# Transformer layer with routed experts: wait order and the source of the last chunks' transposed rows

## The edit

It makes seven edits. On ACT the copy of the second chunk's x into its high part goes behind the first square and the first copy of the values. The bound's arithmetic on DVE, its broadcast matmul on PE and its write on ACT go ahead of the steps that belong to the last set's norms. On POOL the second half of the last pair's division goes ahead of the first low part of the shared weights. The transposed high and low parts of chunks 2 and 3 are written to a scratch tensor in HBM (four transfers of 1 MB) once made, with the first load of expert weights waiting until they are out. They are read back by four transfers, gated on expert tiles 37, 39, 41 and 43 being through the down product. The second transposes, with their copies and subtractions, go. The token tiles whose expert results DVE adds beside each shared unit are divided differently.

```diff
 # project_qkv, scalar
-        split_x(1)                       # was behind split_w(2)
...
                 if i == LAST:
                     make_norm(n)
+                    act.wait_ge(top_done, 3)
+                    act.wait_ge(k_blank, 2)
+                    write_bound(lambda out, src: nc.scalar.activation(out, src, ACT.Copy), 0, 1)
                 if i >= 1:
                     make_high(i - 1)
...
+                if i == 0:
+                    split_x(1)
...
-        act.wait_ge(top_done, 3)
-        act.wait_ge(k_blank, 2)
-        write_bound(lambda out, src: nc.scalar.activation(out, src, ACT.Copy), 0, 1)
 # project_qkv, vector
         nc.vector.tensor_reduce(k_one[:], v_ps[0:1, 0:KV_HEADS], AX.X, ALU.min).then_inc(top_least, 1)
+        dve.wait_ge(top_turned, 2)
+        nc.vector.tensor_scalar(less_one[:], v_ps[:, P:P + 1], 1.0, None, ALU.subtract).then_inc(top_done, 1)
+        dve.wait_ge(top_done, 1)
+        for z, row in enumerate(BOUND_ROWS):
+            half = slice(64 * z, 64 * z + 64)
+            nc.vector.tensor_scalar(bound[half, :], less_one[half, :], ident[half, row:row + 1], 1.0, ALU.mult, ALU.add
+                                    ).then_inc(top_done, 1)
         multiply_half(LAST, 0)
         dve.wait_ge(normed, CHUNKS)
...
         nc.vector.tensor_reduce(least_row[0:96, :], least[0:96, :], AX.X, ALU.min).then_inc(top_least, 1)
-        (the same seven lines)
 # project_qkv, tensor
-        norms(CHUNKS - 1, 2)
         pe.wait_ge(top_least, 4)
         nc.tensor.matmul(v_ps[:, P:P + 1], all_ones[0:1, :], k_one[:], start=True, stop=True).then_inc(top_turned, 1)
+        norms(CHUNKS - 1, 2)
 # transform, sync
+            for n in range(HALF_CHUNKS, CHUNKS):
+                sp.wait_ge(turned_low, (n + 1) * TILES)
+                for part, src in enumerate((t_hi[n], t_lo[n])):
+                    sp.dma_start(l_s[n - HALF_CHUNKS, part].rearrange("p (k t) -> p k t", k=KC), src.bitcast(F32)).then_inc(late_out, DMA)
             sp.wait_ge(logit_made, CHUNKS)
+            sp.wait_ge(late_out, 2 * HALF_CHUNKS * DMA)
             load_experts(0)
...
             load_experts(2)
+            for j in range(2 * HALF_CHUNKS):
+                n, part = divmod(j, 2)
+                sp.wait_ge(e_downed, LATE_FROM + 2 * j)      # LATE_FROM was 38, is 37
+                sp.dma_start((late_hi, late_lo)[part][n][:].bitcast(F32), l_s[n, part].rearrange("p (k t) -> p k t", k=KC)
+                             ).then_inc(late_in, DMA)
 # transform, gpsimd
-            shared_low(0)
             divide_last(1)
+            shared_low(0)
             shared_low(1)
 # transform, scalar: the copy late_ps -> late_hi goes; vector: the subtraction into late_lo goes
-            WEIGHED_BESIDE = [(), (0, 1), (2, 3, 4), (5, 6), (7, 8), (9, 10, 11), (12, 13, 14), (15,)]
+            WEIGHED_BESIDE = [(), (0, 1), (2, 3, 4), (5, 6, 7), (8, 9), (10, 11, 12), (13, 14, 15), ()]
 # transform, tensor
-                    pe.wait_ge(late_low, LATE_TURNS)
+                    pe.wait_ge(late_in, 2 * HALF_CHUNKS * DMA)
...
-                if LATE_FROM <= tile < LATE_FROM + LATE_TURNS:
-                    turn_late(tile - LATE_FROM)
```

More of the change, by code:

```diff
@@ L334, in vector @@
         nc.vector.tensor_reduce(k_one[:], v_ps[0:1, 0:KV_HEADS], AX.X, ALU.min).then_inc(top_least, 1)
[L335 to L340, removed]
         dve.wait_ge(top_turned, 2)
@@ L349, in vector @@
                                     ).then_inc(top_done, 1)
+        multiply_half(LAST, 0)
+        dve.wait_ge(normed, CHUNKS)
+        nc.vector.tensor_reduce(least[0:96, CHUNKS - 1:CHUNKS], norm[0:96, :], AX.X, ALU.min).then_inc(top_least, 1)
+        dve.wait_ge(top_least, 5)
+        nc.vector.tensor_reduce(least_row[0:96, :], least[0:96, :], AX.X, ALU.min).then_inc(top_least, 1)
         dve.wait_ge(top_turned, 3)
@@ L964, in attend, with transform @@
     return dict(sync=sync, scalar=scalar, gpsimd=gpsimd, vector=vector, tensor=tensor), ended, first, first_loaded, load_x, spread_inverse, stage_sums
-def transform(nc, ins, out, x_s, y_s, ident, small, place, a_hi, a_lo, wo_hi, wo_lo, w_gate, fold, eps, rows, o_c, d_c, d_x, staged,
+def transform(nc, ins, out, x_s, y_s, l_s, ident, small, place, a_hi, a_lo, wo_hi, wo_lo, w_gate, fold, eps, rows, o_c, d_c, d_x, staged,
               inverted, inverse_in, x_in, attention, ended, load_x, spread_inverse, stage_sums):
@@ L976, in transform @@
         HALF_CHUNKS = CHUNKS // 2
-        LATE_TURNS = HALF_CHUNKS * TILES
         stats, moments, spread, scale, offset, slots, weights, table, owner = small
@@ L1038, in transform @@
         sums_ps = bank[2:6]
-        x_ps, gu_ps, act_ps, late_ps, y_ps = bank[6:8], bank[0:2], bank[2], bank[3], bank[4:6]
+        x_ps, gu_ps, act_ps, y_ps = bank[6:8], bank[0:2], bank[2], bank[4:6]
         sw_in = [sem(f"sw_in{p}") for p in range(SHARED)]
@@ L1058, in transform @@
             sem(n) for n in ("x_turned", "x_kept", "e_gated", "e_silued", "e_acted", "act_turned", "act_kept", "e_downed", "y_kept")]
-        late_turned, late_high, late_low = sem("late_turned"), sem("late_high"), sem("late_low")
+        late_out, late_in = sem("late_out"), sem("late_in")
         returned = [sem(f"returned{t}") for t in range(T)]
@@ L1062, in transform @@
         block = c.enter_context(nc.Block())
-        LATE_FROM = 38
+        LATE_FROM = 37
         FIRST_ROWS = 7
-        assert SLOT_TILES - LATE_FROM > LATE_TURNS
+        assert SLOT_TILES > LATE_FROM + 2 * (2 * HALF_CHUNKS - 1)
         def halves_of(n):
@@ L1184, in _ @@
             load_shared(3)
+            divide_last(1)
             shared_low(0)
-            divide_last(1)
             shared_low(1)
@@ L1309, in _ @@
                 nc.scalar.activation(x_t[b][:], x_ps[b][:].rearrange("p (k t) -> p k t", k=KC), ACT.Copy).then_inc(x_kept, 1)
[L1311 to L1316, removed]
                 act.wait_ge(e_gated, tile + 1)
@@ L1794, in owner_of @@
                 return pe.value_load(owner[0:1, tile:tile + 1], min_val=0, max_val=EXPERTS - 1)
[L1796 to L1803, removed]
             turn_gathered(0)
@@ L1847, in layer @@
         x_s, y_s = dram("x_scratch", TOKENS, DIM), dram("y_scratch", SLOT_TILES * P, DIM)
+        l_s = dram("late_scratch", CHUNKS // 2, 2, P, KC * CHUNK)
         sb = lambda n, s, d=F32: c.enter_context(nc.sbuf_tensor(n, s, d))
@@ L1914, in layer @@
         attention_and_before = dict(sync=sync, scalar=scalar, gpsimd=gpsimd, vector=vector, tensor=tensor)
-        transform(nc, ins, out, x_s, y_s, ident, small, place, a_hi, a_lo, wo_hi, wo_lo, w_gate, fold, eps, rows, o_c, d_c, d_x, staged,
+        transform(nc, ins, out, x_s, y_s, l_s, ident, small, place, a_hi, a_lo, wo_hi, wo_lo, w_gate, fold, eps, rows, o_c, d_c, d_x, staged,
                   inverted, inverse_in, x_in, attention_and_before, ended, load_x, spread_inverse, stage_sums)
```

## What the kernel has to compute

```
x = layernorm(x + attention(x))            # x: 2 x 1024 x 512; 32 heads of 16, 8 key/value heads,
                                           # rotary embedding, causal softmax, output matrix Wo
x = layernorm(x + moe(x) + shared(x))      # shared(x) = silu(g) * u @ Wd, hidden size 512
moe(x): logits = x @ gate_w.T; softmax; two best of 16 experts, weights normalised to sum 1
        expert e: silu(g) * u @ w_down[e], hidden size 128
```

## The kernel as it stood

| | |
|---|---|
| Time, median of 3 | 732.39 us (731.98 to 734.89) |
| The profiled execution | 733.25 us, span 731.1 us |
| PE busy | 707.3 us (97%) |
| ACT busy | 436.4 us (60%) |
| DVE busy | 420.1 us (57%) |
| POOL busy | 168.6 us (23%) |
| The chain that ended last | PE 78%, ACT 8%, issue 5%, DVE 5%, DMA 3%, POOL 1% |
| HBM traffic | read 72.19 MB, written 31.98 MB |

### Profiler output for the unedited kernel

How to read it: one execution, slowest core, us unless ns; L and a number is a source line. 1 busy time by engine, 2 the same in 40 slices (tenths; PEclk the granted TensorE clock), 3 DMA queues, 4 the chain that set the end, 5 groups by cost and what they waited for, 6 DMA issues and landing times.

```text
span 731.1 us, 12315 instructions
## 1 busy us (share of the span) xinstructions
PE 707.3 (97%) x4407; PEld 446.3 (61%) x4407; DVE 420.1 (57%) x772; ACT 436.4 (60%) x594; POOL 168.6 (23%) x173
## 2 busy tenths in 40 slices
PE   8999979999999999999999999999999999999994
PEld 7677733333333333333378788887777777778883
DVE  2899873464646465464666534673333333444896
ACT  3554479999999999999945553111222222332256
POOL 0526020211000000000006651144233233206740
PEclk9999989999999999999999999999999999999998
DMA  8144958665767586574349116019955555425663
GB/s 313 64 152 153 203 165 239 110 114 97 125 103 122 84 135 97 105 111 91 99 90 360 57 58 216 1 35 369 356 162 172 164 159 167 145 87 150 195 217 145
DMA packets 56493, 109.47 MB, mean 150 GB/s; under 512 B 11568, under 2 KB 21424, under 8 KB 56432
## 3 DMA queue, kind: packets, MB, share of 16 engines
q1 hardware_dynamic: 40736, 70.89, 40.1%
q0 software_dynamic: 7216, 23.86, 10.9%
q10 hardware_dynamic: 8480, 13.91, 5.1%
HBM read 72.19 MB, written 31.98 MB: 142 GB/s over the span
## 4 chain that ended last, share of the span: by engine, by line
PE 78%; ACT 8%; issue 5%; DVE 5%; DMA 3%; POOL 1%; ACTq 0%; DVEq 0%; POOLq 0%
PE out_ps L932 14%; PE ring L915 12%; PE bank L1780 11%; PE bank L1651 9%; PE acc L481 9%; ACT prob L800 6%; PE bank L1790 6%; PE bank L1611 5%; PE bank L1696 4%; PE bank L1761 3%; DMA w<-in_w_qkv 2%; DVE rows L1546 1%; PE bank L1634 1%; DVE stats L1375 1%; DMA x_g<-x_scratch,table 1%
## 5 line engine op out<-in xcount | busy, mean ns | idle before, releaser
L800 ACT ACTIVATE prob<-ring 128x1024 f32<-128x1024 f32 (+1 forms) x320 | 266.2, 1031 | 3.1 <-PE ring L915 3.1
L932 PE MATMUL out_ps<-prob,v_st 128*32 128x512 f32 (+3 forms) x1536 | 157.8, 498 | 0.3 <-DVE prob L891 0.3
L915 PEld LDWEIGHTS ring<-q_st,k_st 64*128 64x128 f32 x768 | 66.9, 187 | 131.2 <-ACT prob L800 88.8
L891 DVE TENSOR_TENSOR prob<-prob,cap 128x256 f32<-128x256 f32 (+1 forms) x192 | 96.8, 518 | 70.7 <-ACT prob L800 68.8
L915 PE MATMUL ring<-q_st,k_st 64*128 64x512 f32 (+3 forms) x768 | 131.8, 412 | 3.4 <-POOL k_st L419 1.6
L1780 PE MATMUL bank<-w_all,x_t 128*128 x376 | 91.6, 386 | 0.0
L1321 ACT ACTIVATE gate<-bank 128x128 f32<-128x128 f32 x47 | 13.0, 277 | 101.4 <-PE bank L1780 101.4
L1780 PEld LDWEIGHTS bank<-w_all,x_t 128*128 128x128 f32 x376 | 67.7, 190 | 9.0
L1167 POOL DMA_INDIRECT x_g<-x_scratch,table x47 | 44.6, 948 | 96.3 <-PE bank L1761 94.6
L1524 DVE TENSOR_TENSOR acts<-bank,gate 128x128 f32<-128x128 f32 x47 | 13.7, 291 | 77.5 <-ACT gate L1321 77.5
L932 PEld LDWEIGHTS out_ps<-prob,v_st 128*32 128x32 f32 x1536 | 33.5, 108 | 39.6 <-issue 27.5
(11 more groups left out here) (235 smaller groups left out, 1135.0 us busy)
## 6 DMA issues: line engine op xcount, KB each, us to landing
y_scratch<-y ACTq DMA_DIRECT2D x47, 256.0 KB, 2.5
q_scratch<-parts SPq DMA_DIRECT2D x32, 256.0 KB, 3.4
q_st<-q_scratch SPq DMA_DIRECT2D x32, 256.0 KB
w_all<-in_w_gate_up SPq DMA_DIRECT2D x16, 512.0 KB, 8.7
k_st<-k_scratch SPq DMA_DIRECT2D x96, 64.0 KB
q_st<-q_scratch SPq DMA_DIRECT2D x32, 128.0 KB
rows<-in_x SPq DMA_DIRECT2D x4, 1024.0 KB, 10.7
o_c<-o_t SPq DMA_DIRECT2D x64, 64.0 KB, 3.8
```

What stands on the lines that cost most here:

```text
L800: nc.scalar.activation(prob_view(kt, j, a, b), score_view(ring[n % 3], kt, half, j), ACT.Exp, scale=SCALE).then_inc(expd, 1)
L891: nc.vector.tensor_tensor(diag, diag, cap[:].unsqueeze(1).to_broadcast([P, heads, P]), ALU.min).then_inc(masked, 1)
L915: last = nc.tensor.matmul(view[:, 2 * z + jj if j is None else z, :], k_st[parity][rows, kt * P:(kt + 1) * P], q_st[parity][rows, jj, a:b] ...
L932: last = nc.tensor.matmul(out_ps[VW * h:VW * (h + 1), a:b], v_st[g % 2][:, kt, :], prob_of(kt)[:, h, a - first_of(kt):b - first_of(kt)], s ...
```

## Timing with the edit

The kernel now needs 1.0% less time.

The changed kernel takes 725.26 us (median of 4 runs, 724.74 to 726.49), against 732.83 us for the kernel before in the same sessions: 7.6 us less, a ratio of 0.9895 with a 95% interval of 0.9879 to 0.9910. The profiled execution took 726.49 us, the longest of the four, with a span of 724.7 us, 6.4 us less than the span before. The traces account for those 6.4 us.

A forecast was written before the change was run, and what follows sets the result against it. The prediction took PE, busy 97% of the span, to bound the kernel. Its terms, -1.6 + 0.2 - 1.6 - 3.0 - 1.0, summed to -7.0 us, so 725.4 us, range 723 to 728.8.

The forecast's parts named there:

- The start: At the first norm: PE's idle wait for the first square goes once ACT copies the second chunk's x later, minus 1.6 us.
- The entry to attention: Before the first scores: no gain from the earlier bound, flag `loose` later, plus 0.2 us; minus 1.5 if the bound's write gates.
- The wait of tile 12's product for the last division on POOL: At tile 12's output product: with the order swapped on POOL the division is done some 10 us early, minus 1.6 us.
- The second transposes: At the expert tiles: eight tiles with second transposes, spaced 3.63 then about 3.57 us against 3.21, give back about 3.0 us.
- The transfers: Reloads cost PE nothing if the last lands within about 9 us; stores delay the first expert load by perhaps 10 us.
- The strongest way to a slower kernel: In the last ten tiles: 1 MB reloads over 12 us each slow token gathers and starve PE, then about 734 us.
- The end: Before the final additions: a 1.53 us DVE weighing leaves, one row count less stands beside an earlier unit, minus 1.0 us.

## Looking back

### Why the time fell by 7.6 us, and where the forecast was off

The main cause: PE bounds the kernel, and work and idle time were taken from it in three places; at the end DVE and ACT no longer set the pace. Eight groups of repeated transposes beside the expert tiles had cost PE 2.6 us. A first square that came late on ACT had cost it 1.6 us of idle time, and 1.6 us more at the half clock that followed. A wait for a division on POOL had cost 1.9 us, and the last steps of DVE and ACT 0.8 us. For the 4 MB that are stored and reloaded instead, the traces show no wait of PE. The profiled execution, the slowest of the four, shows 6.4 us less, since its first matmuls ran at half clock instead.

With only the orders and the division of the weighings changed, the second transposes kept and nothing stored, the kernel took 728.92 us against 732.77; with only the stored rows, in the old orders, it took 731.05 us. These gains make 5.6 us by medians and 6.4 us by ratios, the whole change 7.6 us. The intervals allow the same, but that the pieces add is read from the traces and not shown by the times.

**The start (forecast: PE's idle 1.60 us ahead of the first norm goes with the late square, so minus 1.6).** The mechanism was right and the size was incomplete. In the kernel before, the granted clock was 0.57 on average from 22 to 26 us, right behind the idle time, and twelve matmuls took 4.54 us that take 2.96 us at full clock. The forecast left out this second 1.6 us. The half clock stood there in all three traces with the old order and in none of the five with the new one; that the idle time brings it about is the likely reading, but no run changed the idle time alone. The new order reached the transpose behind the last projection at 88.06 and 88.17 us in two traces, and at 88.22 us in one with more warm-up matmuls, against 91.45 us before, which is 3.3 us. In two other traces, that of the changed kernel itself among them, it came at 89.7 to 89.8 us, because there the clock was at half from about 12 us and the first 36 matmuls took 10.0 instead of 8.4 us. What brings that early half clock is open. With the copy put back in its old place the transpose stood at 91.53 us and the kernel took 727.38 us. So this term is 1.6 us in some executions and 3.3 us in others. With the smaller one, and 0.5 us given back at the entry to attention, the profiled execution is 6.4 us ahead; with the larger one and nothing given back the terms sum to 3.3 + 1.9 + 2.6 + 0.8 = 8.6 us, and the measured 7.6 us lie between.

The Trainium skill's page "TensorE: Matmul & The Clock Gate", in "What's actually happening", says that the clock of the array has two states, 1.2 and 2.4 GHz, and that the point at which it changes varies between runs of the same kernel. The traces agree with the two: the stretch from 12 to 14 us of the changed kernel shows 0.50, those from 16 us on 1.00, and a value between, as 0.75 from 14 to 16 us, lies where one passes into the other. They also show the clock differ at the start with the same order of instructions there, with 10.0 us for the first 36 matmuls in two traces and 8.4 us in two others.

**The entry to attention (forecast: nothing to win, plus 0.2 us for a later flag, although the trace named the bound's write as what the first scores waited for).** Right. Before attention every engine reads a flag and branches on it, and the first scores followed that flag and not the bound. The bound was written 3 us ahead of the first scores and didn't speed them up. From the transpose to the flag `loose` it took 4.4 us before and 4.5 us after, with the bound's arithmetic now ahead of the flag's. From the transpose to the first scores it took 6.05 us before; over the five other traces with the new order here it was 5.9 to 6.1 us, and 6.60 us in the profiled one. I first put that 0.5 us down to warm-up matmuls at half clock, and this fell: with the same slow matmuls another trace had the scores 1.43 us after the flag, against 2.10 us there. The distance from flag to scores varies by 0.7 us, and no run shows why.

**The wait of tile 12's product for the last division on POOL (forecast: minus 1.6 us).** Right, and 0.3 us too small. The wait of 1.66 us is gone wherever the division goes ahead of the low part of the shared weights, and stands at 1.65 us in the one kernel that has the stored rows and the old order. Without it the product starts 0.35 us after the transposes ahead of it, before these end at 0.60 us (405.85, 406.20 and 406.45 in the changed kernel), which is worth 0.25 us more. From the first output product to that of tile 12 it took 42.0 us in both traces with the old order and 40.1 us in all six with the new one: 1.9 us.

**The second transposes (forecast: minus 3.0 us).** Right mechanism, 0.4 us too much. The expert tiles and the step into the shared expert took 152.21 us before and 149.66 us after, 2.6 us less. The spacing fell from 3.57 to 3.20 us, but the last tile takes 3.00 us, because PE now reaches it ahead of ACT's copy (0.18 us idle), and the step behind it takes 2.85 us instead of 2.65. The forecast had taken the same gain from all eight. With only the transposes put back on PE, and neither ACT's copies nor DVE's subtractions, the stretch was 152.28 us and the kernel took 728.25 us: PE's own time for the transposes was the whole cost.

**The transfers (forecast: they cost PE nothing).** Right. The last reload was issued at 638.9 us and landed 6.8 us later, 2.2 us before PE needed it. The expert weights were issued at 440.3 us, against 441.3 us before, though all else there runs 3 us earlier: the stores hold them up by 2 us, where the forecast allowed 10, and the first expert tile starts only 58 us after the issue. The strongest way to a slower kernel, reloads of over 12 us each, didn't come: they took 6.8 to 8.6 us.

**The end (forecast: minus 1.0 us, as a weighing of 1.53 us on DVE leaves the place between the last low part and the final additions, and one row count less stands beside an earlier unit).** 0.8 us, and most of it from the row count. From the shared expert's third chunk to the first final addition it took 65.9 us in both traces with the old list of weighings, and 65.1 us in all six with the new one. Ahead of the product of the next-to-last shared unit DVE now has two row counts of 0.69 us where it had three. Counted from the start of the third chunk, it made that product at 54.1 us before, right behind its other work, and at 53.5 us after, where it even waits 0.15 us for PE. ACT's steps behind that product shift with it, and the last low part, which needs them, starts at 63.75 us before and at 63.17 us after: 0.6 us. From there to the first addition it took 2.18 us before and 1.96 us after, since with the weighing gone DVE waits 1.27 us for PE's product. So the weighing that left the last place gave only 0.2 of its 1.53 us. This split is read from the traces; no run changed one of the two alone. The chain is PE's there now; by this trace, more weighing moved forward would bring nothing.

The total, 725.4 us forecast and 725.26 us measured, is closer than its terms, and that is luck. The start was too small by up to 1.7 us and the wait for the division by 0.3, the transposes and the end were too large by 0.4 and 0.2, and not every execution has the larger gain at the start.

### What to carry to other kernels

Idle time of the bounding engine can be worth more than its length where matmuls at half clock follow it, here 1.6 us behind 1.6, so read the duration of the matmuls after a gap, not only the gap. The releaser that a row names need not be the gate: check what else the engine has to read before it can go on, and price a moved instruction by what stands behind it on its own engine. The length of a step that is moved away isn't the gain either, if another engine's result comes almost as late: 1.53 us gave 0.2. A recomputation on the bounding engine can be replaced by a round trip through HBM when the DMA engines have room and the reload's gate leaves more than its landing time; here 9.0 us were left for 6.8.

### What was not expected of the hardware

The first gathers of token rows, issued together with loads of expert weights, landed after 6.7 to 7.7 us from one execution to the next. In the two traces where PE idled 2.01 us for them, the product behind ran at half clock; in the six where it idled 1.02 to 1.83 us it did not. The chain of the kernel with only the orders and the weighings changed:

```profile
488.06 7.70 DMA x_g<-x_scratch,table
495.77 0.04 issue
495.81 1.04 PE bank L1763 x4
496.85 3.96 PE bank L1698 x12
```

The chain of the whole change:

```profile
488.66 6.71 DMA x_g<-x_scratch,table
...
495.41 0.66 PE bank L1760 x4
496.07 2.77 PE bank L1695 x12
```

One gather slower by 1.0 us thus cost 2.6 us in all: 1.0 us of waiting, 0.4 us in the transposes and 1.2 us in the product. It was so in the profiled executions of both part kernels, order edits alone and stored rows alone, which took 731.39 and 733.41 us, 2.5 and 2.4 us above the medians of their kernels, and it may be a part of why runs of one kernel differ by up to 4.3 us. What makes a gather slow was not tried.
